# Edge loop of a four-layer graph network: products made for pairs of tiles, comparisons on ScalarE, weight products two pairs ahead

### Which function is being tuned?

```python
# 21250 edges, 1250 nodes, MUL = 128; x0: (N, 128), x1: (N, 128, 3)
tpw = h @ W_mlp4 / sqrt(64)                  # (E, 512)
w1, w2, w3, w4 = jnp.split(tpw, 4, axis=-1)
s0, s1 = x0[sender], x1[sender]
y0, y1 = edge_attrs[:, 0:1], edge_attrs[:, 1:4]
p1 = w1 * s0 * y0
p2 = (w2 * s0)[:, :, None] * y1[:, None, :]
p3 = w3[:, :, None] * s1 * y0[:, None, :]
p4 = w4 * jnp.einsum('eum,em->eu', s1, y1) / SQRT3
m0 = jnp.concatenate([p1, p4], axis=-1)
m1 = jnp.concatenate([p2, p3], axis=1)
msg0 = jax.ops.segment_sum(m0, receiver, num_segments=num_nodes)
msg1 = jax.ops.segment_sum(m1, receiver, num_segments=num_nodes)
```

### Which lines change?

VectorE makes the products of two tiles with one instruction each for the scalar part (512 elements) and the vector part (1536 elements), written out for all pairs and not in a hardware loop. Its order is now: scalar products of pair j+1, sums of tile 2j-1, vector products of pair j+1, sums of tile 2j. A new semaphore tells it when the matmul that reads the last scalar part of a slot is done. The comparison leaves VectorE: ScalarE makes it as Relu(1 - Abs(i - receiver)), four Abs of 128x32 and one Relu of 128x128 for four tiles, before the scaling. TensorE makes the weights of pair k+2, not k+1, ahead of the sums of pair k.

```diff
@@ -393,6 +393,7 @@
         s_rrow_ok = sem("s_rrow_ok")
         s_sa_ok = sem("s_sa_ok")
         s_scat_done = sem("s_scat_done")
+        s_scal_done = sem("s_scal_done")
         s_eq_ok = sem("s_eq_ok")
         s_sel_ok = sem("s_sel_ok")
         s_scattered0 = sem("s_scattered0")
@@ -1124,20 +1125,24 @@
                     w = (c1 - c0) * MUL
                     ins = t.matmul(PS[quad * DB:(quad + 1) * DB, bank, o0 * MUL:o0 * MUL + w], sel4[:, s, v * DB:(v + 1) * DB],
                                    prod[:, s, c0 * MUL:c1 * MUL], start=start, stop=stop, tile_position=(0, quad * DB))
+                    if c0 == 5:
+                        ins.then_inc(s_scal_done, 1)
                 ins.then_inc(s_scat_done, 1)
 
             def two_groups(i, par, last=False):
                 for k in range(GT):
-                    if k + 1 < GT:
-                        tpw(k + 1, par, i * (2 * TP) + (TP * par + 2 * (k + 1)))
+                    if k + 2 < GT:
+                        tpw(k + 2, par, i * (2 * TP) + (TP * par + 2 * (k + 2)))
                     elif not last:
-                        pe.wait_ge(s_h3_in1 if par == 0 else s_h3_in0, i * 16 + 16 * (par + 1))
-                        tpw(0, 1 - par, i * (2 * TP) + TP * (par + 1))
+                        if k + 2 == GT:
+                            pe.wait_ge(s_h3_in1 if par == 0 else s_h3_in0, i * 16 + 16 * (par + 1))
+                        tpw(k + 2 - GT, 1 - par, i * (2 * TP) + (TP * par + 2 * (k + 2)))
                     for q in range(2):
                         scat(2 * k + q, i * (2 * TP) + (TP * par + 2 * k + q))
             pe.wait_ge(s_h3_in0, 16)
             tpw(0, 0, 0)
             pe.wait_ge(s_wa_cp, 2 * KT + 3)
+            tpw(1, 0, 2)
             with pe.Fori(0, G // 4 - 1) as i:
                 two_groups(i, 0)
                 two_groups(i, 1)
@@ -1609,11 +1614,20 @@
             act.wait_ge(s_w1_in, 16 * 6)
             A(w_o0[:, 1, :], w_o0[:, 1, :], ACT.Copy, scale=3.0 ** -0.5).then_inc(s_wo_ok, 1)
 
-            def scaled_onehots(m, par, n, n4):
+            def scaled_onehots(m, par, n, n4, group):
 
                 s, c = m % 4, m * RW
+                if m == 0:
+                    act.wait_ge(s_gidx_ok, group)
                 if m % 4 == 0:
-                    act.wait_ge(s_eq_ok, n4)
+                    act.wait_ge(s_sel_ok, n + (2 * TP))
+                    for q in range(4):
+                        ins = A(eq4[:, m // 4, q * DB:(q + 1) * DB], iota_dst[:, 0:DB], ACT.Abs,
+                                bias=gslot[:, par, (m + q) * RW + R_DL:(m + q) * RW + R_DL + 1])
+                    ins.then_inc(s_eq_ok, 1)
+                    act.wait_ge(s_eq_ok, n4 + n4 - 1)
+                    A(eq4[:, m // 4, :], eq4[:, m // 4, :], ACT.Relu, scale=-1.0, bias=1.0).then_inc(s_eq_ok, 1)
+                    act.wait_ge(s_eq_ok, n4 + n4)
                 act.wait_ge(s_scat_done, n + 1)
                 for y in range(4):
                     ins = A(sel4[:, s, y * DB:(y + 1) * DB], eq4[:, m // 4, s * DB:(s + 1) * DB], ACT.Copy,
@@ -1623,7 +1637,7 @@
             with act.Fori(0, G // 4) as i:
                 for par in range(2):
                     for m in range(TP):
-                        scaled_onehots(m, par, i * (2 * TP) + (TP * par + m), i * 4 + (2 * par + m // 4 + 1))
+                        scaled_onehots(m, par, i * (2 * TP) + (TP * par + m), i * 4 + (2 * par + m // 4 + 1), i * 2 + (par + 1))
 
             def x2_in(b):
                 act.wait_ge(s_xt_ps, 2 * NB + b + 1)
@@ -1753,7 +1767,7 @@
 
             v.memset(empty, 0.0).then_inc(s_empty_ok, 1)
             dve.wait_ge(s_empty_ok, 1)
-            v.memset(empty[:, :, 0:1], -1.0).then_inc(s_empty_ok, 1)
+            v.memset(empty[:, :, 0:1], 1.0).then_inc(s_empty_ok, 1)
             v.memset(blk, 0.0)
             dve.wait_ge(s_dst_in, 16)
             v.tensor_scalar(blk_i, dsti, DB.bit_length() - 1, None, ALU.arith_shift_right)
@@ -1768,7 +1782,7 @@
             v.tensor_tensor(tot_e[:, 1:NDB], cum_e[:, 1:NDB, EC - 1], cum_e[:, 0:NDB - 1, EC - 1], ALU.subtract).then_inc(s_tot_ok, 1)
 
             dve.wait_ge(s_rec_in, 48)
-            v.tensor_copy(rec[:, :, R_DL], dl_i)
+            v.tensor_scalar(rec[:, :, R_DL], dl_i, -1.0, None, ALU.mult)
             v.tensor_copy(rec[:, :, R_SRCF], srci)
             v.tensor_copy(rec[:, :, R_SRCI].bitcast(i32), srci)
             v.memset(rec[:, :, 3], 0.0)
@@ -2113,25 +2127,26 @@
             dve.sem_inc(s_sel_ok, 2 * TP)
             dve.sem_inc(s_gsum_ok, 4)
 
-            def products(m, par, n, n_pair, n_gath):
-
-                s = m % 4
-                if m == 0:
-                    dve.wait_ge(s_gidx_ok, n_pair)
-                if m % 4 == 0:
-                    dve.wait_ge(s_sel_ok, n + (2 * TP - 4))
-                    dl = gslot[:, par, :].rearrange("p (t k) -> p t k", k=RW)[:, m:m + 4, R_DL:R_DL + 1]
-                    v.tensor_tensor(eq4[:, m // 4, :].rearrange("p (t n) -> p t n", t=4),
-                                    iota_dst[:, 0:DB].unsqueeze(1).to_broadcast([128, 4, DB]),
-                                    dl.to_broadcast([128, 4, DB]), ALU.is_equal).then_inc(s_eq_ok, 1)
-                xg = ring[:, m, :].rearrange("p (q n) -> p q n", q=4)
-                w = PS[:, (0, 1, 6, 7)[s], :].rearrange("p (q n) -> p q n", q=4)
-                pr = prod[:, s, :].rearrange("p (h q n) -> p h q n", h=2, q=4)
-                dve.wait_ge(s_gath[m], n_gath)
-                dve.wait_ge(s_tpw_ps, n + (2 - m % 2))
-                v.tensor_tensor(pr[:, :, 0, :], w[:, 0:3:2, :], xg[:, 0:1, :].to_broadcast([128, 2, MUL]), ALU.mult)
-                v.tensor_tensor(pr[:, :, 1:4, :], w[:, 1:4:2, :].unsqueeze(2).to_broadcast([128, 2, 3, MUL]),
-                                xg[:, 1:4, :].unsqueeze(1).to_broadcast([128, 2, 3, MUL]), ALU.mult).then_inc(s_prod_ok, 1)
+            def of_pair(j):
+                m, s = 2 * j % TP, 2 * j % 4
+                xg = ring[:, m:m + 2, :].rearrange("p t (q n) -> p t q n", q=4)
+                w = PS[:, (0, 6)[j % 2]:(0, 6)[j % 2] + 2, :].rearrange("p t (h g n) -> p t h g n", h=2, g=2)
+                return xg, w, prod[:, s:s + 2, :].rearrange("p t (h q n) -> p t h q n", h=2, q=4)
+
+            def scalar_products(j):
+                m = 2 * j % TP
+                xg, w, pr = of_pair(j)
+                dve.wait_ge(s_gath[m], 16 * (j // 4 + 1))
+                dve.wait_ge(s_gath[m + 1], 16 * (j // 4 + 1))
+                dve.wait_ge(s_tpw_ps, 2 * j + 2)
+                if j >= 2:
+                    dve.wait_ge(s_scal_done, 2 * j - 2)
+                v.tensor_tensor(pr[:, :, :, 0, :], w[:, :, :, 0, :], xg[:, :, 0:1, :].to_broadcast([128, 2, 2, MUL]), ALU.mult)
+
+            def vector_products(j):
+                xg, w, pr = of_pair(j)
+                v.tensor_tensor(pr[:, :, :, 1:4, :], w[:, :, :, 1, :].unsqueeze(3).to_broadcast([128, 2, 2, 3, MUL]),
+                                xg[:, :, 1:4, :].unsqueeze(2).to_broadcast([128, 2, 2, 3, MUL]), ALU.mult).then_inc(s_prod_ok, 2)
 
             def add_sums(m, n, word):
                 b = ((word >> (6 * (m % 4))) & 63).with_bounds(min_val=0, max_val=NDB - 1)
@@ -2140,24 +2155,20 @@
                 d = acc[:, bass.ds(b * 256, 256)]
                 v.tensor_tensor(d, PS[:, 2 + m % 4, 0:256], d, ALU.add).then_inc(s_gsum_ok, 1)
 
-            def two_groups(i, par, last=False):
-                for m in range(TP):
-                    if m + AHEAD < TP:
-                        products(m + AHEAD, par, i * (2 * TP) + (TP * par + m + AHEAD), None, i * 32 + 16 * (par + 1))
-                    elif not last:
-                        products(m + AHEAD - TP, 1 - par, i * (2 * TP) + (TP * par + m + AHEAD), i * 2 + (par + 2),
-                                 i * 32 + 16 * (par + 2))
-                    if m % 4 == 0:
-                        word = dve.value_load(gpk[0:1, m // 4, bass.ds(i * 2 + par, 1)], min_val=0, max_val=64 ** 4 - 1)
-                    add_sums(m, i * (2 * TP) + (TP * par + m), word)
-            products(0, 0, 0, 1, 16)
-            products(1, 0, 1, None, 16)
-            products(2, 0, 2, None, 16)
-            with dve.Fori(0, G // 4 - 1) as i:
-                two_groups(i, 0)
-                two_groups(i, 1)
-            two_groups(G // 4 - 1, 0)
-            two_groups(G // 4 - 1, 1, last=True)
+            scalar_products(0)
+            vector_products(0)
+            words = []
+            for j in range(NT // 2):
+                if j + 1 < NT // 2:
+                    scalar_products(j + 1)
+                if j >= 1:
+                    add_sums(2 * j - 1, 2 * j - 1, words[(2 * j - 1) // 4])
+                if j + 1 < NT // 2:
+                    vector_products(j + 1)
+                if j % 2 == 0:
+                    words.append(dve.value_load(gpk[0:1, j % 4 // 2, j // 4:j // 4 + 1], min_val=0, max_val=64 ** 4 - 1))
```

(2 more changed lines are left out.)

### What did one profiled run look like?

How to read it: one execution, slowest core, us unless ns; L and a number is a source line. 1 busy time by engine, 2 the same in 40 slices (tenths; PEclk the granted TensorE clock), 3 DMA queues, 4 the chain that set the end, 5 groups by cost and what they waited for, 6 DMA issues and landing times.

```text
span 1624.8 us, 24360 instructions
## 1 busy us (share of the span) xinstructions
PE 1417.9 (87%) x7887; PEld 795.2 (49%) x7887; DVE 1326.4 (82%) x2088; ACT 749.6 (46%) x1591; POOL 489.1 (30%) x489
## 2 busy tenths in 40 slices
PE   1978999538788888699999999969999999999997
PEld 1555445313333334666666666855544444444565
DVE  8885999997999999679999999789567747874244
ACT  1285655528555555645555555443144523431400
POOL 1788888730000112066666666000000000000000
PEclk9998999859999999789999999979999999999999
DMA  4201000126112110366666667100211120121301
GB/s 134 59 6 9 6 7 6 37 73 171 65 32 66 59 45 11 112 184 192 195 196 190 188 194 179 33 1 26 95 47 64 52 77 26 52 93 45 126 26 45
DMA packets 70906, 130.91 MB, mean 81 GB/s; under 512 B 12890, under 2 KB 31436, under 8 KB 70717
## 3 DMA queue, kind: packets, MB, share of 16 engines
q0 software_dynamic: 23568, 60.29, 14.7%
q1 hardware_dynamic: 44531, 63.26, 11.8%
q10 hardware_dynamic: 2746, 6.59, 1.2%
HBM read 106.43 MB, written 23.47 MB: 80 GB/s over the span
## 4 chain that ended last, share of the span: by engine, by line
PE 37%; DVE 22%; issue 17%; POOL 14%; DVEq 3%; DMA 3%; ACT 2%; POOLq 0%; ACTq 0%
PE PS L1249 19%; POOL recs L681 14%; DVE arena L1984 7%; PE PS L1214 5%; DVE arena L2141 5%; DVE arena L1980 3%; PE PS L1331 3%; PE PS L1311 2%; DVE arena L2133 1%; DVEq L2151 1%; PE PS L1321 1%; DVE arena L2132 1%; DVEq L2141 1%; PE PS L1176 1%; DVE cnt_d L1765 1%
## 5 line engine op out<-in xcount | busy, mean ns | idle before, releaser
L1249 PE MATMUL PS<-arena 128*125 128x512 f32 x640 | 275.2, 592 | 0.0
L681 POOL DMA_INDIRECT recs<-arena x170 | 245.1, 1442 | 89.6 <-issue 89.6
L1619 ACT ACTIVATE arena<-arena,gslot 128x32 f32<-128x32 f32 x832 | 182.3, 309 | 145.6 <-DVE arena L2124 145.6
L746 POOL DMA_INDIRECT arena<-xup,gidx x208 | 198.0, 952 | 118.0 <-issue 51.6
L1037 PE MATMUL PS<-arena 125*128 125x512 f32 (+1 forms) x480 | 190.0, 533 | 44.6 <-DVE arena L1984 44.6
L1125 PE MATMUL PS<-arena 128*32 128x128 f32 (+1 forms) x3328 | 219.5, 306 | 7.3 <-ACT arena L1619 2.0
L1125 PEld LDWEIGHTS PS<-arena 128*32 128x32 f32 x3328 | 170.1, 109 | 108.0 <-ACT arena L1619 55.6
L2133 DVE TENSOR_TENSOR arena<-PS,arena 128x768 f32<-128x768 f32 x208 | 205.2, 986 | 0.0
L1249 PEld LDWEIGHTS PS<-arena 128*125 128x125 f32 x640 | 120.0, 188 | 154.1 <-issue 153.6
L1037 PEld LDWEIGHTS PS<-arena 125*128 125x128 f32 x480 | 85.5, 191 | 149.0 <-issue 77.8
L1564 ACT ACTIVATE arena<-arena,c 125x1250 f32<-125x1250 f32 x80 | 107.0, 1338 | 101.1 <-DVE arena L1980 101.0
(11 more groups left out here) (376 smaller groups left out, 2160.3 us busy)
## 6 DMA issues: line engine op xcount, KB each, us to landing
arena<-in_spline_wT SPq DMA_DIRECT2D x16, 1024.0 KB, 5.2
arena<-uv_rows SPq DMA_DIRECT2D x14, 610.4 KB
arena<-h_rows SPq DMA_DIRECT2D x26, 256.0 KB, 4.2
h_rows<-arena SPq DMA_DIRECT2D x24, 256.0 KB, 2.8
arena<-xup,gidx POOLq DMA_INDIRECT x208, 3.5
cnt_rows<-cnt_s SPq DMA_DIRECT2D x1, 3051.8 KB
recs<-arena POOLq DMA_INDIRECT x170
xup<-arena SPq DMA_DIRECT2D x10, 250.0 KB
```

The costliest lines, as they stand in the source:

```text
L681: pool.indirect_dma_start(out=recs, out_offset=bass.IndirectOffsetOnAxis(pos[:, c:c + 1], 0), in_=rec[:, c, :], in_offset=None).then_inc(s ...
L746: pool.indirect_dma_start(out=ring[:, m, :], out_offset=None, in_=xup, in_offset=bass.IndirectOffsetOnAxis(gidx[:, par, m:m + 1], 0))\
L1249: return t.matmul(PS[:NP, y2_bank(half, b), :], lhs[:, (k * HB + b) * NP:(k * HB + b + 1) * NP], w[:, k * D:(k + 1) * D], start=(first and ...
L1619: ins = A(sel4[:, s, y * DB:(y + 1) * DB], eq4[:, m // 4, s * DB:(s + 1) * DB], ACT.Copy, scale=gslot[:, par, c + R_Y + y:c + R_Y + y + 1])
```

### How fast was the old version?

| | before |
|---|---|
| device time, median of three | 1632.51 us |
| profiled execution, its own time | 1626.65 us |
| span of the profiled execution | 1624.8 us |
| TensorE busy / VectorE busy / ScalarE busy | 87% / 82% / 46% of the span |
| matmuls of the sums (L1125), first start to last start | 701.8 to 1028.9 us |
| between 800 and 900 us: TensorE, VectorE, ScalarE, GpSimd busy | 98.01, 100.00, 56.07, 63.60 us |
| granted TensorE clock there; DMA share | 1.00; 0.65 |

### What was predicted before the run?

VectorE sets the edge loop's pace with TensorE close behind: 3.00 us a pair for both against 3.16 saves 0.16 x 104 = 17 us, less about 1 us at the start, giving 1617 us, 8 in 10 between 1605 and 1632.

### Did it help?

The kernel now needs 1.4% less time.

The changed kernel takes 1603.88 us (median of 10 runs, 1600.23 to 1611.01) against 1626.76 us for the kernel before on the same chip (10 runs). The ratio is 0.9858 with a 95% interval of 0.9832 to 0.9883: 23 us, or 1.4%, faster. The 1632.51 us that the kernel before started from is the median of three of these ten runs, two of them among its three slowest.

The account below looks back on a forecast made before the run.

Parts of the forecast that it names:

- VectorE's sum: Edge loop, VectorE: a pair of tiles should cost 0.60 + 1.68 + 0.66 = 2.94 us, 0.22 less than 3.16.
- if VectorE alone set the pace: Edge loop: with VectorE as the only limit the gain would be 23 us; not all expected, since TensorE is next.
- TensorE's term: Edge loop, TensorE: needs 2.89 to 3.08 us a pair, weights taking 1.06 and the second tile's sums following after 0.82 to 1.01.
- the pair of engines: Edge loop, VectorE and TensorE together: 3.00 us a pair, saving 0.16 x 104 = 17 us.
- the lower bound of 0.82: TensorE, distance between two tiles' sums: at least the 0.82 us that the loads of one tile take.
- The upper bound: TensorE, distance between two tiles' sums: at most 1.01 us, as from one tile's sums to the next weights.
- TensorE is next: Edge loop: TensorE is close behind VectorE, at 2.89 to 3.08 us a pair, so the full 23 us isn't expected.
- The start: Start of the edge loop: products that wait for two gathers instead of one give about 1 us back.
- ScalarE fits: Edge loop, ScalarE: four Abs add 0.9 us, the Relu with waits about 0.8, making 5.2 of 6.0 us.
- The feared way to a slower kernel: VectorE-TensorE hand-overs: if 0.3 us a pair is exposed, the loop grows 31 us, to 1664 us; slower at all 0.10.

### Why was the forecast wrong?

The forecast was 1617 us, 1605 to 1632 with 8 chances in 10. It started from 1632.51 us and so meant 15.5 us faster. The time was 1603.88 against 1626.76 us: faster, as forecast, but by 23 us, and 1.1 us outside the range.

The main cause of the gain is VectorE's work. Before the change VectorE had no pause in the edge loop and spent 3.16 us on a pair of tiles: moving the comparison to ScalarE took 0.10 us of that, and making each product instruction for two tiles instead of one took 0.12. With both put back on VectorE, and the new order, the written-out loop and the weights two pairs ahead all kept, the time was 0.9998 of the kernel before (0.9977 to 1.0018). With the comparison alone put back the gain shrank from 1.4% to 0.8%, with products of one tile alone to 0.6%.

The 13 us between 1617 and 1603.88 come from several terms, counted here from the two profiled executions and so only roughly: about 6 from the time that the forecast started from, 3 from the loop, under 4 from what lies behind it, under 1 from the start.

- VectorE's sum was right. The forecast had 2.94 us a pair from the kernel before's rows (0.33, 0.87 and 0.20 us for its three kinds of instruction, hence 0.06 us fixed in each), and "if VectorE alone set the pace, the gain would be 23 us". Its rows after show 0.60 + 0.33 + 1.67 + 0.33 = 2.93. That the whole program gained 23 us too is luck: the loop gave 19.9 of them.
- The time that the forecast started from was too high. It took its 16 us off 1632.51, the median of three runs. Ten runs of the kernel before, beside the changed one, have a median of 1626.76, and two later sets 1623.19 and 1622.85. From 1626.76 the same sum gives 1611 us with a range of 1599 to 1626, and 1603.88 lies inside.
- The step of the working that failed is TensorE's term, a size and not the mechanism. The forecast put a pair at 2.89 to 3.08 us on TensorE and took 3.00 for the pair of engines, a saving of 17 us. Measured: 2.94 in the rows and 2.954 over the loop, which got 19.9 us shorter, as the sums of a second tile start 0.87 us after the first's when they need not wait, near the lower bound of 0.82 and far from the upper of 1.01. In most pairs of the kernel before this couldn't be read, because TensorE waited there for the second tile's product. But its trace has pairs without that wait: near the start of the loop, at a granted clock of 1.00, 32 loads stand in one stretch of 1.69 us, and the pair takes 707.43 - 704.48 = 2.95 us. About every 25 us there is one with 1.72 us. So the 0.87 was there to be found:

```profile
704.48 0.30 PEld L1111 LDWEIGHTS PS<-arena 64*128 64x128 f32 x4 [0.20 <-issue]
705.54 1.69 PEld L1125 LDWEIGHTS PS<-arena 128*32 128x32 f32 x32 [0.76 <-issue]
707.43 0.30 PEld L1111 LDWEIGHTS PS<-arena 64*128 64x128 f32 x4 [0.20 <-issue]
```

- The upper bound that made this term too slow, 1.01 us, is from a tile's sums to the next weights, where the way that the array is divided changes, 128x32 for the sums and 64x128 for the weights. The Trainium skill, TensorEngine Tiling (Array Packing), Tiling Modes, Key Properties, states that "changing tiling mode (not just tile) drains the TensorE". The traces agree in sign: 1.01 us over the change, 0.87 without it. No run separates the change of mode from the rest of that step.
- The forecast's point that TensorE is next was right, and shows only when VectorE is cut further: with half of each sum left out, 0.27 us a pair less on VectorE, the time stayed at 0.9877 of the kernel before, against 0.9858. With one matmul in eight of the sums left out on top it fell to 0.9805, and TensorE's own pair to at most 2.57 us. So the change used up TensorE's room almost exactly: 2.93 us of VectorE against 2.94 of TensorE.
- The start, where the scalar product now waits for two gathers, was forecast to give back 1 us; the first sum starts 0.4 us later (702.2 against 701.8). That says little, as in six variants of the changed kernel it starts anywhere from 698.7 to 707.0.
- ScalarE fits, as forecast. Four Abs and one Relu with their waits add 1.42 us for four tiles, where 1.7 was reckoned; ScalarE is busy 82.75 of 100 us and still waits for TensorE. Abs, Relu and Copy follow each other without a table load: 0.43 us from the Relu's start to the next copy's. The Trainium skill, ScalarE: Activation LUTs, Table sets: the hidden batching unit, says that relu, copy, identity and abs are in every table set, and the trace agrees.
- The feared way to a slower kernel, hand-overs of 0.3 us a pair, didn't come about, but it isn't empty. With the weights made one pair ahead of the sums, as before, the changed kernel was 8 to 10 us slower (0.9922 of the kernel before): VectorE's products then started only 1.37 us after the weights that they read were begun, and TensorE waited in turn. The forecast gave no value to the second pair of lead. While VectorE is the slower engine by 0.2 us a pair, the lead, the new order and the written-out loop are together worth nothing that the runs can tell from zero; once the two engines are equal, the lead alone is worth 8 to 10 us.
- Of the 23.3 us between the two profiled executions 3.8 lie behind the loop, which the forecast left out. From the last start of the sums to the end the kernel before takes 595.9 us and the changed one 592.1. The transposes right behind the loop take 27.1 us from first to last start before (1030.9 to 1058.0) and 25.5 after (1010.9 to 1036.4); with both savings taken back they take 25.6, so this doesn't come from VectorE's work in the loop. Which part of the change does it wasn't tried. The rest may be scatter between executions: six variants of the changed kernel, with the same code behind the loop, take 592.4 to 595.3 us there.

### What carries over to other kernels?

Price an engine by the distance between its starts: two sizes of one instruction give its fixed part, and that part times the instructions saved was right to 0.01 us a pair. Before halving the gain for the next engine, ask whether its longest observed step is a wait or a change of mode and not work, and look through the whole trace for a place where it doesn't wait: one such pair gave TensorE's 2.95 us before the change. Take the starting time from more than three runs where single runs of one kernel differ by 16 us, as here (1619 to 1635). When two engines that feed each other come out equal, a lead of one more stage can carry a third or more of the gain.

### What did the runs show of the hardware?

- On VectorE back-to-back instructions overlap by 0.08 us, and about 0.06 us of the distance between their starts is fixed: a 256-element sum takes 0.41 us from start to end, but its successor starts 0.33 us after it; 1536 elements, 1.75 and 1.67 us.
- Eight small matmuls of a tile's sums, issued as sixteen instructions, pass at 0.87 us a tile in a stream. Leaving out one of the eight took the sums of two tiles from 1.88 to 1.51 us, a fifth and not an eighth.
- A stream of indirect gathers of 128 rows starts one every 1.25 us on GpSimd, though each is shown busy for 0.95 us; with a copy of the indices every eight tiles that is 2.76 us a pair, only 0.18 under TensorE's 2.94.
- A row's named releaser can be the wrong one: the sums that began 0.12 us behind the end of a vector product are put down to ScalarE.
